# Graph network and attention on 8 cores: the last block of 512 nodes in two of 256, with other orders of the steps

## What was changed

- `BLOCKS`: seven blocks of 512 nodes, then two of 256. A load of a block of 256 holds 8 node tiles of 128 x 256, so a unit has two products of 256 columns where it had one of 512. All steps of the chain have the block's width.
- `WHOLE_LOADS`: 33 loads are whole, 38 were; 31 are split, 26 were.
- `h_parts`: the products of `h` with the weights of r and z are a step of their own, which may come ahead of the sums; the products with the message are added to them in the same banks.
- The denominators are gathered in a bank of the sums (`DEN`), which is free after the last block's sums are taken, instead of the bank `GC`.
- All places in `STEP` and `LAST_STEP`, and a new `PRE_STEP` for the last but one block, are other numbers, as are the distances of the tiles' steps and `AHEAD`. The mask has its own count (`NMASK`).

The further places of the diff give every tile and slice the block's width in the same way. The diff, cut to its core:

```diff
-NCH = N // CH
 NT = N // P
-Q = 4
-H = 2
-NPC = NT // H
-NPIECE = NCH * NPC
-NLOAD = NPIECE * H // Q
+Q, H = 4, 2
+BLOCKS = (4, 4, 4, 4, 4, 4, 4, 2, 2)
+NB = len(BLOCKS)
+TILE0 = tuple(sum(BLOCKS[:b]) for b in range(NB))
+UNIT = NT // Q
+UNITS = UNIT * NT
+END = tuple(UNIT * (t + r) for t, r in zip(TILE0, BLOCKS))
+NPC = END[0] // 2
+NPIECE = UNITS // 2
+NLOAD = NPIECE // 2
+NMASK = NT // Q
+LOAD = Q * CH
 OWN = 0
 RING, SPLIT = 5, 7
 MRING, PB = 2, 3
-AHEAD = 4
+AHEAD = 3
 GROUPS = ((0, 4), (4, 12), (12, 32))
-WHOLE_LOADS = ((2, 5, 7), (0, 1, 2, 3, 4, 6), (1, 3, 4, 6), (1, 3, 4, 6), (2, 3, 4, 6), (2, 3, 4, 6), (2, 3, 4, 6), (2, 3, 4, 6))
+WHOLE_LOADS = ((4,), (0, 1, 2, 3, 4, 5), (3, 4, 5), (3, 4, 5), (3, 4, 5), (3, 4, 5), (3, 4, 5), (3, 4, 6, 7))
 STEP = {
-    "sums taken": 0, "h turned": 0, "msg product": 1, "hT": 0, "msgT": 0, "r, z and hn products": 3, "r, z and hn": 6,
-    "in product": 5, "reset part": 3, "kept part": 6, "candidate's argument": 6, "candidate": 10, "gate": 9,
-    "gru turned": 9, "residual": 11, "norms": 14, "invert": 15, "invert again": 15, "normalise": 15,
-    "h1 normalised": 16, "values high": 22, "keys turned": 18, "keys high": 19, "keys low": 19, "values low": 23,
-    "norms kept": 22,
+    "sums taken": 0, "h turned": -11, "msg product": 0, "hT": 0, "msgT": 0, "r, z and hn products": 2,
+    "r, z and hn": 10, "in product": 5, "reset part": 5, "kept part": 6, "candidate's argument": 6, "candidate": 10,
+    "gate": 7, "gru turned": 8, "residual": 8, "norms": 16, "invert": 15, "invert again": 15, "normalise": 15,
+    "h1 normalised": 20, "values high": 23, "keys turned": 20, "keys high": 22, "keys low": 20, "values low": 23,
+    "norms kept": 20, "h parts": 2,
+}
+PRE_STEP = {
+    "sums taken": 2, "h turned": -10, "msg product": 2, "hT": -2, "msgT": 7, "r, z and hn products": 5,
+    "r, z and hn": 9, "in product": 6, "reset part": 6, "kept part": 6, "candidate's argument": 6, "candidate": 9,
+    "gate": 8, "gru turned": 9, "residual": 12, "norms": 15, "invert": 14, "invert again": 16, "normalise": 16,
+    "h1 normalised": 20, "values high": 28, "keys turned": 23, "keys high": 25, "keys low": 23, "values low": 33,
+    "norms kept": 22, "h parts": 5,
 }
 LAST_STEP = {
-    "sums taken": 0, "h turned": 0, "msg product": 2, "hT": 0, "msgT": 1, "r, z and hn products": 6, "r, z and hn": 5,
-    "in product": 8, "reset part": 6, "kept part": 6, "candidate's argument": 7, "candidate": 7, "gate": 9,
-    "gru turned": 10, "residual": 9, "norms": 9, "invert": 12, "invert again": 13, "normalise": 14,
-    "h1 normalised": 10, "values high": 15, "keys turned": 15, "keys high": 11, "keys low": 19, "values low": 22,
-    "norms kept": 15,
+    "sums taken": 4, "h turned": -7, "msg product": 9, "hT": 3, "msgT": 11, "r, z and hn products": 14,
+    "r, z and hn": 16, "in product": 18, "reset part": 13, "kept part": 16, "candidate's argument": 15,
+    "candidate": 29, "gate": 18, "gru turned": 20, "residual": 32, "norms": 35, "invert": 32, "invert again": 32,
+    "normalise": 32, "h1 normalised": 37, "values high": 37, "keys turned": 39, "keys high": 42, "keys low": 46,
+    "values low": 42, "norms kept": 48, "h parts": 13,
 }
-
-ADD, EXP, SUM, LOW, WEIGH = 1, 2, 5, 3, 7
-SPACING, TAIL_SPACING = 8, 2
+MASK_LEAD = 1
+
+ADD, EXP, SUM, LOW, WEIGH = 1, 5, 7, 6, 10
+SPACING, TAIL_SPACING = 8, 3
...
-        g = t // R
-        first = NT * (g + 1) + (STEP if g < NCH - 1 else LAST_STEP)["keys low"] + 1
-        s = max(s + (SPACING if s < NCH * NT else TAIL_SPACING), first)
+        b = block_of(t)
+        s = max(s + (SPACING if s < UNITS else TAIL_SPACING), END[b] + step_of(b)["keys low"] + 1)
...
+    DEN = AGG[NB % 2]
...
-    MASK_SLOT = [SLOT[R * g] - 2 for g in range(NCH)]
-    MASK_LOAD = {SLOT[R * (g - MRING + 1) - 1] + ADD + 1: g for g in range(MRING, NCH)}
-    AT = {step: {NT * (g + 1) + (STEP if g < NCH - 1 else LAST_STEP)[step]: g for g in range(NCH)} for step in STEP}
+    MASK_SLOT = [SLOT[Q * g] - MASK_LEAD for g in range(NMASK)]
+    MASK_LOAD = {SLOT[Q * (g - MRING + 1) - 1] + ADD + 1: g for g in range(MRING, NMASK)}
+    AT = {step: {END[b] + step_of(b)[step]: b for b in range(NB)} for step in STEP}
...
         def sums(g):
 
-            act.wait_ge(s_agg, NPC * (g + 1))
+            act.wait_ge(s_agg, END[g] // 2)
             if g:
                 act.wait_ge(s_msgps, g)
-            nc.scalar.activation(aggT[:, :], AGG[g % 2], ACT.Copy,
+            nc.scalar.activation(aggT[:, 0:width(g)], AGG[g % 2][:, 0:width(g)], ACT.Copy,
                                  scale=1.0 / (H_SCALE * A_SCALE)).then_inc(s_aggT, 1)
...
         def aggregate(u):
 
-            c, j, n = u // NT, u % NT, u // H
-            if j == 0:
+            c, n = block_of(u // UNIT), u // H
+            w, tiles = width(c), Q // BLOCKS[c]
+            first = tiles * (u - UNIT * TILE0[c])
+            if first == 0:
                 wait_chunk(c)
-            if whole(n):
-                if u % H == 0:
+            if u % H == 0:
+                if whole(n):
                     wait_piece(pe, n)
-                if c == 0:
-                    pe.wait_ge(s_h0, j + 1)
-                last = nc.tensor.matmul(AGG[c % 2], lhsT=h0[:, j, :], rhs=piece(n)[:, u % H, :], start=j == 0, stop=j == NT - 1)
-            else:
-                if split_count(n) == 0 and u % H == 0:
-                    pe.wait_ge(s_h0lo, len(GROUPS))
-                if u % H == 0:
+                else:
+                    if split_count(n) == 0:
+                        pe.wait_ge(s_h0lo, len(GROUPS))
                     wait_lo(pe, n)
-                hi, lo = split_hi[:, split_buffer(n), u % H, :], split_lo[:, split_buffer(n), u % H, :]
-                nc.tensor.matmul(AGG[c % 2], lhsT=h0_hi[:, j, :], rhs=hi, start=j == 0, stop=False)
-                nc.tensor.matmul(AGG[c % 2], lhsT=h0_hi[:, j, :], rhs=lo, start=False, stop=False)
-                last = nc.tensor.matmul(AGG[c % 2], lhsT=h0_lo[:, j, :], rhs=hi, start=False, stop=j == NT - 1)
+            for j in range(first, first + tiles):
+                at = CH * (u % H) + w * (j - first)
+                sums, part = AGG[c % 2][:, 0:w], slice(at, at + w)
+                if whole(n):
+                    if c == 0:
+                        pe.wait_ge(s_h0, j + 1)
+                    last = nc.tensor.matmul(sums, lhsT=h0[:, j, :], rhs=piece(n)[:, part], start=j == 0, stop=j == NT - 1)
+                else:
+                    hi, lo = split_hi[:, split_buffer(n), part], split_lo[:, split_buffer(n), part]
+                    nc.tensor.matmul(sums, lhsT=h0_hi[:, j, :], rhs=hi, start=j == 0, stop=False)
+                    nc.tensor.matmul(sums, lhsT=h0_hi[:, j, :], rhs=lo, start=False, stop=False)
+                    last = nc.tensor.matmul(sums, lhsT=h0_lo[:, j, :], rhs=hi, start=False, stop=j == NT - 1)
             if u % H == H - 1:
                 last.then_inc(s_agg, 1)
 
@@ -904,39 +938,44 @@
         def turn_h(g):
             if g:
                 pe.wait_ge(s_t, g)
-            for r in range(R):
-                last = turn(block_cols(GA, r), h0[:, R * g + r, :])
+            for r in range(BLOCKS[g]):
+                last = turn(block_cols(GA, r), h0[:, TILE0[g] + r, :])
             last.then_inc(s_hps, 1)
+
+        def h_parts(g):
+
+            h = hT[:, g % 2, 0:width(g)]
+            pe.wait_ge(s_hT, g + 1)
+            if g:
+                pe.wait_ge(s_kl, g)
+            else:
+                pe.wait_ge(s_w, 16)
+            product(GC[:, 0:width(g)], 4, h, stop=False)
+            product(GA[:, 0:width(g)], 5, h, stop=False)
 
         def message(g):
             pe.wait_ge(s_aggT, g + 1)
             if g:
                 pe.wait_ge(s_qn, g)
-            else:
-                pe.wait_ge(s_w, 16)
-            product(GB, 0, aggT[:, :]).then_inc(s_msgps, 1)
+            product(GB[:, 0:width(g)], 0, aggT[:, 0:width(g)]).then_inc(s_msgps, 1)
 
         def gates(g):
-            h = hT[:, g % 2, :]
-            pe.wait_ge(s_hT, g + 1)
+            w = width(g)
+            msg = msgT[:, 0:w]
             pe.wait_ge(s_msg, g + 1)
-            if g:
-                pe.wait_ge(s_kl, g)
-            product(GC, 4, h, stop=False)
-            product(GC, 1, msgT[:, :], start=False).then_inc(s_rps, 1)
-            product(GB, 6, h)
-            product(GA, 5, h, stop=False)
-            product(GA, 2, msgT[:, :], start=False).then_inc(s_zps, 1)
+            product(GC[:, 0:w], 1, msg, start=False).then_inc(s_rps, 1)
+            product(GB[:, 0:w], 6, hT[:, g % 2, 0:w])
+            product(GA[:, 0:w], 2, msg, start=False).then_inc(s_zps, 1)
 
         def candidate(g):
             pe.wait_ge(s_z, g + 1)
-            product(GA, 3, msgT[:, :]).then_inc(s_nps, 1)
+            product(GA[:, 0:width(g)], 3, msgT[:, 0:width(g)]).then_inc(s_nps, 1)
 
...
         def logits(t):
-            pe.wait_ge(s_kl, max(t // R, OWN) + 1)
```

(93 more changed lines are left out.)

49 lines of the change are left out of this document (24 added, 25 removed).

## The computation

```python
h = relu(layernorm(x))
agg = adj @ h
msg = relu(agg @ W_msg.T + b_msg)
i_r, i_z, i_n = split(msg @ W_ih.T + b_ih)
h_r, h_z, h_n = split(h @ W_hh.T + b_hh)
r, z = sigmoid(i_r + h_r), sigmoid(i_z + h_z)
n = tanh(i_n + r * h_n)
x = x + (1 - z) * n + z * h
h = relu(layernorm(x))
norm = ||h||                                   # of each row
cos = beta * (h @ h.T) / (norm @ norm.T + 1e-7)
x = x + softmax(cos + (1 - adj) * -1e9, axis=1) @ h
```

## Where the time went without the edit

| | before |
|---|---|
| time, median of 3 runs | 386.16 us (385.52 to 386.94) |
| the profiled execution, its own time | 386.12 us |
| span of its slowest core, core 1 | 384.5 us |
| TensorE matmul busy | 323.8 us (84%) |
| VectorE busy | 259.1 us (67%) |
| ScalarE busy | 190.7 us (50%) |
| last unit of the last block done | about 338 us |
| chain that ended last | TensorE 53%, VectorE 22%, issue 9%, ScalarE 8%, DMA 4% |

### Profiler output for the unedited kernel

One profiled execution on the slowest core, in us unless ns is written; L12 is line 12 of the kernel. 1 busy time (PEld: TensorE's weight loads), 2 busy tenths in 40 slices (PEclk: granted clock), 3 DMA queues, 4 the chain that ended last, 5 costly groups with the idle time before them and its releaser, 6 DMA issues.

```text
span 384.5 us, 4790 instructions; the slowest of 8 cores (380.1 to 384.5 us)
## 1 busy us (share of the span) xinstructions
PE 323.8 (84%) x1069; PEld 142.9 (37%) x1069; DVE 259.1 (67%) x577; ACT 190.7 (50%) x379; POOL 1.2 (0%) x9
## 2 busy tenths in 40 slices
PE   0689959989997999799989999899979997994283
PEld 0244414434443444344434443344434443441131
DVE  3789945786487747893689557782878278726762
ACT  0629014284465554673558354763655445434462
POOL 1000000000000000000000000000000000000000
PEclk9999969989998999999999999899989999998569
DMA  5999980688439963599079925994299806000000
GB/s 121 375 333 327 334 308 7 241 301 280 157 109 282 342 222 140 169 333 352 21 238 304 334 111 182 299 319 185 106 270 318 288 3 220 2 0 0 1 0 34
DMA packets 11119, 76.58 MB, mean 199 GB/s; under 512 B 1488, under 2 KB 1488, under 8 KB 2000
## 3 DMA queue, kind: packets, MB, share of 16 engines
q1 hardware_dynamic: 10800, 76.22, 59.7%
q10 hardware_dynamic: 288, 0.00, 0.0%
HBM read 75.96 MB, written 0.26 MB: 198 GB/s over the span
## 4 chain that ended last, share of the span: by engine, by line
PE 53%; DVE 22%; issue 9%; ACT 8%; DMA 4%; DVEq 1%; SPq 0%; ACTq 0%
PE ps L888 14%; PE ps L902 13%; DVE hT L611 5%; PE ps L895 4%; PE ps L896 4%; PE ps L897 4%; DMA xs<-x_nodes 4%; PE ps L867 4%; ACT h1n L470 3%; DVE p L739 2%; PE ps L956 2%; PE ps L988 2%; PE ps L989 2%; PE ps L957 2%; PE ps L958 2%
## 5 line engine op out<-in xcount | busy, mean ns | idle before, releaser
L888 PE MATMUL ps<-adj_ring,h 128*128 128x512 f32 x288 | 134.0, 602 | 0.0
L888 PEld LDWEIGHTS ps<-adj_ring,h 128*128 128x128 f32 x288 | 53.9, 191 | 52.7 <-issue 48.7
L592 DVE SCALAR_TENSOR_TENSOR split_lo<-adj_ring,split_hi 128x1024 f16<-128x1024 f32 x52 | 63.1, 1221 | 6.5 <-ACT split_hi L406 4.3
L406 ACT ACTIVATE split_hi<-adj_ring 128x1024 f16<-128x1024 f32 x52 | 51.7, 1044 | 0.3 <-DMA adj_ring<-adj_t 0.3
L483 ACT ACTIVATE p_hi<-p,p_bias 128x512 f16<-128x512 f32 x32 | 23.1, 721 | 46.4 <-DVE p L739 45.1
L895 PE MATMUL ps<-split_hi,h_hi 128*128 128x512 f16 x104 | 40.2, 386 | 0.0
L896 PE MATMUL ps<-split_lo,h_hi 128*128 128x512 f16 x104 | 40.0, 385 | 0.0
L897 PE MATMUL ps<-split_hi,h_lo 128*128 128x512 f16 x104 | 39.9, 384 | 0.0
L634 DVE SCALAR_TENSOR_TENSOR tT<-rT,qn 128x512 f32<-128x512 f32 x8 | 5.5, 692 | 47.3 <-ACT qn L437 47.3
L739 DVE SCALAR_TENSOR_TENSOR p<-mask_ring,ps 128x512 f32<-128x512 f32 x32 | 21.9, 686 | 17.3 <-PE ps L958 15.6
L902 PE MATMUL ps<-hT,wT 128*128 128x512 f32 x48 | 24.7, 625 | 4.8 <-ACT msgT L428 4.8
(11 more groups left out here) (109 smaller groups left out, 381.7 us busy)
## 6 DMA issues: line engine op xcount, KB each, us to landing
adj_ring<-adj_t SPq DMA_DIRECT2D x62, 1024.0 KB, 8.7
mask_ring<-adj_t SPq DMA_DIRECT2D x8, 1024.0 KB, 7.0
xs<-x_nodes SPq DMA_DIRECT2D x1, 1280.0 KB, 14.5
xs<-x_nodes SPq DMA_DIRECT2D x1, 512.0 KB, 8.4
wT<-weights_t SPq DMA_DIRECT2D x1, 448.0 KB, 25.8
xs<-x_nodes SPq DMA_DIRECT2D x1, 256.0 KB, 3.5
out_nodes<-x_rest SPq DMA_DIRECT2D x1, 256.0 KB, 3.1
bias<-biases ACTq DMA_DIRECT2D x1, 3.5 KB, 3.7
```

Of the source, the lines that this page charges most:

```text
L406: nc.scalar.activation(split_hi[:, split_buffer(n), :, :], piece(n), ACT.Copy, scale=A_SCALE).then_inc(s_hi, 1)
L592: nc.vector.scalar_tensor_tensor(out=split_lo[:, split_buffer(n), :, :], in0=piece(n), scalar=A_SCALE, in1=split_hi[:, split_buffer(n), :, ...
L888: last = nc.tensor.matmul(AGG[c % 2], lhsT=h0[:, j, :], rhs=piece(n)[:, u % H, :], start=j == 0, stop=j == NT - 1)
```

## Timing with the edit

Faster: a run takes 6.7% less time than it did.

The changed kernel takes 361.04 us (359.52 to 361.76, 4 runs) against 386.55 us (385.52 to 387.67, 4 runs) beside it: a ratio of 0.933, 95% interval 0.929 to 0.938, 25.5 us less. The forecast was 377 us with a range of 367 to 385 us: the direction held, the size did not.

A forecast was written before the change was run, and what follows sets the result against it. TensorE was taken to set the stream's pace, with a latency-bound tail behind it. From 386.2 us, 3 off for the stream, 13.4 off for tail latency and 7 given back made 376.8; predicted 377 us, range 367 to 385.

The forecast's parts named there:

- so I count 3 us gained: Stream of blocks: 20 units moved from whole to split save TensorE 4.2 us, less something for narrower products, leaving 3 us.
- VectorE gets ten more passes [...] which it has room for.: Stream of blocks: five more split loads add ten VectorE passes of 1.22 us, spread over the blocks, with room for them.
- The tail: Behind the last unit, some 46 us of chained latencies: 13.4 us less from half width, 7 us given back.
- 13.4 us less latency: Tail: products 3.0 us less, ScalarE passes 1.9, other wide steps 4, the last tiles' stretch about 4.5.
- 7 us given back: Tail: the first 256-node block's chain, keys and four tiles stand ahead of or among the last block's steps, costing 7 us.
- 4.5 was said: Tail, last tiles' stretch from 367.1 to 378.7 us: it holds 2 tiles instead of 4, about 4.5 us less.
- 0.3 was said: Tail: a dozen other wide steps of 0.6 to 1.1 us lose about 0.3 us each, 4 us.
- Products of 256 columns may cost a little more per column.: Stream of blocks: narrower products may be slightly dearer per column, so 3 us is counted instead of 4.2 us.
- The other side: Tail: last chain waits for the block ahead's, most of its 17 us added, about 389 us; slower by over 0.5%: 0.09.

## Review

### Why the prediction was right in direction and wrong in size

**The main cause of the outcome is the set of new places and distances of the steps in the full blocks.** With all of the change but the new loads and the blocks of 256, the kernel took 374.7 us against 387.0 (ratio 0.969), and its stream of blocks, up to the last unit of the adjacency product, ended 20.5 us earlier than before; the whole change ends it 19.0 us earlier. (That run also has the products of `h` as a step of their own, the smaller `AHEAD`, the mask's own place and the other bank for the denominators; none of these was tried alone.) In that run the last block of 512 stood at its old places and its tail was 7.8 us longer than before; the 5.9 us that the whole change gains in the tail come with the two blocks of 256 and their own places. With the old places of the full blocks put back alone, the changed kernel took 410.7 us, 49.7 us more. Blocks of 512 took 40.0 to 42.0 us before, and 37.1 us after, for three reasons that the traces separate: TensorE's idle time in a block fell from about 3.0 to 0.9 us; the falls of its clock, which made three of five blocks on the slowest core some 1.7 us longer, no longer happen (granted 0.96 in such a block, 1.00 in all after); and a load moved to the split kind saves 0.7 us, by the run with the old loads put back.

**The step that failed: "so I count 3 us gained" for the stream.** The prediction said that TensorE set the pace at 42.2 busy of 45 us, and then priced only the work that moved: 4.2 us for 20 units, less something for narrow products. It left the idle part and the clock as they were. But the busy share held time at half clock, and the nearly 3 us of each block that were not busy were waits, which are what places decide. The stream gave 19.0 us, not 3. From the taking of the second block's sums on it is 17.3 us shorter, and an estimate from the traces comes near that: TensorE's waits 11.4 us less (17.5 to 6.1), three falls of the clock 5.1, five loads 3.5, and 3.7 the other way for steps of the first block of 256 (below), 16.3 us in all. A fourth fall, at 79.0 us in the second block, is gone too.

The new places made the chain of a block only about 1 us quicker. Counted from the taking of the sums, among the units of the block that is the fourth in both traces, the normalised nodes `h1n` were ready at 25.9 us before and at 24.8 after, the low keys `k_lo` at 28.6 and 27.7. What changed more is where TensorE asks for them: it turns the keys two units later, and the wait for `h1n`, 2.0 us a block, is gone. The gates came no earlier, although the products of `h` are a step of their own now: `zT` was done after 8.9 us before and after 9.1 us now.

**"VectorE gets ten more passes [...] which it has room for."** Five more loads are split in two halves each. By busy time it had room, 28.8 of some 41 us, and in the changed kernel the passes were free. With the new choice of loads alone in the kernel before, it took 405.6 us against 387.0. VectorE, 71% busy, delayed TensorE there: in the wait that was looked at, a split pass of 1.2 us and a mask pass of 2.3 us stood ahead of the low keys in its order. The Trainium skill says of ScalarE, VectorE and GpSimd that their "queues are strict FIFO" (PSUM — Partial Sum Buffer, section "Engine vs sequencer instructions"); the trace of that run agrees, with `k_lo` starting 2.8 us after its input was there, right behind those two. TensorE's waits for `k_lo` were 11.1 us in five blocks, where before it had none. So the parts of the change do not add up: the new loads cost 18.7 us without the new places and save 7.9 us with them and the small blocks.

**The tail.** Said: 13.4 us less latency, 7 us given back, so 6.4 us net. Measured: 46.2 to 40.3 us, 5.9 us. The net is near by some luck, as its terms are not. Three stretches of the last block's chain, each on the slowest core: from the last unit to TensorE taking up the gates' result `gT`, 14.3 us before and 15.4 after; from there to the first product with the last keys, 14.5 and 10.7; the rest, 17.4 and 14.1. So the two later stretches gave 7.1 us, and the first, at half width, gave none and cost 1.2.

The first stretch is where the block ahead stood in the way. The prediction put the end of the first of the two blocks of 256 nodes 13 us ahead of the last and its chain at 17 us. Its sums were taken 23.0 us ahead (298.2 and 321.2 us), since the steps and tiles among the last block's 16 units take TensorE's time too; but its chain took 26 us to the low keys (324.4 us), so they were done 5.0 us after the last unit. The last sums were ready at 321.5 us and TensorE's product with them began at 323.9, behind the turning of those keys, for which it waited 1.7 us, and products for tiles of the blocks ahead; before, it began 0.2 us after its sums. Of the 4.31 us of products, the three that use the message took 1.29 us (326.1 to 327.4), as said, and the two of `h` ran mostly while ScalarE made the message; but this saving did not shorten the stretch. The last tiles, 367.1 to 378.7 us before, took 3.4 us less, where 4.5 was said.

Of a narrower step the fixed part stays: the copy of the sums went from 0.58 to 0.37 us and the high keys from 0.69 to 0.48, 0.21 us less each where 0.3 was said. The Trainium skill gives an ACTIVATE with immediate scale and bias 186 ns + 0.833 ns per column (ScalarE: Activation LUTs, section "What ACT_TABLE_LOAD costs"), which would be 0.61 and 0.40 us here, an estimate; the trace, 0.58 and 0.37, agrees within 0.04 us.

**"Products of 256 columns may cost a little more per column."** They did not. In the changed kernel float16 products of 256 columns start 0.11 us apart, those of 512 columns 0.22, and the records of float32 products 0.22 and 0.43 us. With one last block of 512 the stream ended at 315.2 us instead of 319.3, but these 4.1 us are for the most part steps moved, not dearer products: with two small blocks the chain of the first one falls before the end of the stream. TensorE does seven half-wide float32 products more there, 3.0 us, and six turnings, 0.7 us.

What the halving gives lies in the tail, and only with places that fit: with one last block at the old places and the new distances the tail was 52.9 us, TensorE standing 13.0 us for `h1n`, and the kernel took 369.9 us. Against the tail of before, 46.2 us, the halving would be worth only some 2 us (315.2 + 46.2 = 361.4 against 359.6 us of span); that is a sum of two runs, an estimate, not a run.

**The other side**, a last chain held up behind that of the block ahead, came in a small part: the two chains met, as above, and it cost the 1.2 us of the first stretch, not most of 17.

What stays open: which of the new places and distances carries the gain. Moving one group alone did not show it. With only the keys' steps put two units later in the kernel before, the wait that this aimed at went, and the kernel was 41 us slower, since the tiles' exponentials moved with them, ahead of the candidate's tanh.

### What to carry to other kernels

Where engines run in a fixed order, read from the trace, block by block, at which instruction the bounding engine waits and what stands ahead of its releaser (the instruction that it waits for) in the other engine's order; do not price a new schedule by the work that it moves alone, but count the waits and the clock falls of the stream, here 3 us and up to 1.7 us in each block, as what it can win. A busy share alone does not say that there is room for an extra pass: it matters where in the order the pass stands. And places are a set: change one and re-read all of them, as parts of one such change were worth 8 us less or 19 us more time, depending on whether the others were there.

### What the runs showed of the hardware that was not expected

In the kernel before, TensorE's granted clock fell from 1.00 to 0.50, that is from 2.4 to 1.2 GHz, for a few us at a time in the middle of a stream in which the engine was over 90% busy. On the slowest core it fell at 79.0, 119.9, 242.8 and 283.7 us, for 3.4 us or so, each time within about 1.5 us of the end of a wait for `h1n` of about 2 us. Its timeline at the one of 119.9 us:

```profile
119.36 0.63 PE L867 MATMUL ps<-ident,h1n 128*128 128x128 f32 x4 [2.04 <-ACT h1n L470]
119.83 1.84 PE L888 MATMUL ps<-adj_ring,h 128*128 128x512 f32 x2
121.47 0.63 PE L988 MATMUL ps<-p_hi,xs 128*128 128x512 f16 x1
...
123.46 0.38 PE L897 MATMUL ps<-split_hi,h_lo 128*128 128x512 f16 x1
```

The float16 products take 0.63 us each and then 0.38 again. Three other blocks had a like wait (1.7 to 2.0 us) and no fall (the two such blocks in the middle of the stream took 40.0 and 40.4 us, those with a fall 41.8 to 42.0). The same wait of 1.9 us ended at 241.8 us on core 1 and on core 2 of one execution; core 1's clock fell and core 2's did not, so the length of this wait alone does not decide it. Core 2, with one fall from the third block on instead of three, had a span of 381.1 us against 384.5: 1.7 us for each fall. In the changed kernel, with no wait over 0.6 us in those blocks, no core's clock fell between the second block and the tail, nor did it in those blocks of the slowest core with the new places but the old loads and one last block. So a wait of 2 us went with a loss of up to 3.7 us, the fall included; that the wait brings the fall is read from the order in time and was not tried by itself.
